# Values in pairs, and the causal mask moved into VectorE's maximum, in a fused image-and-attention kernel

## The diff under test

The causal mask of the queries' scores is no longer added by a matmul with the identity. VectorE adds a row of the mask and takes the maximum in one instruction per head (`tensor_tensor_reduce`), without the sign, which ScalarE's copy of the rows now puts in. The values of two groups go into one bank and are transposed together. The filters move from the end of TensorE's loop to behind the first pair of values. The values' weights and the maxima's parts are padded with zeros to 128. The DMA of the maxima's rows is issued by ScalarE. Waits and the order on ScalarE and VectorE follow.

```diff
-        ps_o = bank[:, 6, 0:S]
+        ps_o = bank[:, 6, :].rearrange("p (x s) -> p x s", x=2)
...
# SyncE's load_max_rows is dropped; ScalarE:
-                nc.scalar.copy(top_rows[:, :], ps_mt[0:PARTS * HALF, 0:S]).then_inc(mt_copied, 1)
+                nc.scalar.activation(top_rows[:, :], ps_mt[0:PARTS * HALF, 0:S], ACT.Copy, scale=-1.0).then_inc(mt_copied, 1)
+
+            def send_max_rows(n, hf):
+                act.wait_ge(mt_copied, 2 * n + hf + 1)
+                nc.scalar.dma_start(q_st[KQ:KM, n % 2, hf * HALF:(hf + 1) * HALF, :],
+                                    top_rows[:, :]).then_inc(row_in[hf], 16)
...
# VectorE: max_hi (max_lo alike, on ps_lo and mask_row[:, P:S])
-                nc.vector.tensor_reduce(top[:, 1, g // 2, :, g % 2], ps_hi, AX.X, ALU.max,
-                                        negate=True).then_inc(max_hi_done, 1)
+                for i in range(G):
+                    last = nc.vector.tensor_tensor_reduce(masked[:, 1, i, :], ps_hi[:, i, :], mask_row[:, :], 1.0, MASK,
+                                                          ALU.add, ALU.max, top[:, 1, g // 2, i, g % 2:g % 2 + 1])
+                last.then_inc(max_hi_done, 1)
...
-            def turn_values(n, g):
+            def turn_values(n, c):
+                dve.wait_ge(o_done, T * n + c + 1)
                 need(dve, attn_done, T * (n - 1) + c + 1)
-                nc.vector.transpose(u[:, c, x, :, :].rearrange("p q d -> p (q d)"), ps_o).then_inc(o_turned, 1)
+                nc.vector.transpose(u[:, c, :, :, :].rearrange("p x q d -> p (x q d)"),
+                                    ps_o.rearrange("p x s -> p (x s)")).then_inc(o_turned, 1)
...
# TensorE: hi_scores (lo_scores alike)
+                if g == 3:
+                    need(pe, abs_done, T * upto(n + 3))
                 for b in range(2):
                     for i in range(b * two, (b + 1) * two):
                         hh = head_of(g, i)
-                        nc.tensor.matmul(ps_hi[:, i, :], q[:, hh, P:S], k[:, hh, :],
-                                         start=(i == b * two), stop=False, skip_group_check=True)
-                    last = nc.tensor.matmul(ps_hi[:, b * two:(b + 1) * two, P:S], ident_bf[:, :],
-                                            mask_qk[:, 0:two, :], start=False, stop=True,
-                                            skip_group_check=True)
+                        last = nc.tensor.matmul(ps_hi[:, i, :], q[:, hh, P:S], k[:, hh, :],
+                                                start=(i == b * two), stop=(i == b * two + two - 1),
+                                                skip_group_check=True)
...
# TensorE: filters, and the order of the loop
-                need(pe, max_hi_done, NG * upto(n - 3))
+                need(pe, max_hi_done, NG * upto(n - 4) + (3 if live(n - 3) else 0))
...
-                    values(i - 1, 1)
+                    values(i - 1, 0)
+                if live(i + 3):
+                    filters(i + 3)
                 if live(i - 2):
                     project(i - 2)
...
-                if live(i - 1):
-                    values(i - 1, 2)
                 if i == 0:
                     pe.wait_ge(sign_ready, 1)
-                if live(i + 3):
-                    filters(i + 3)
...
# TensorE: padded operands
-                    last = nc.tensor.matmul(ps_v[:, t, :], c_t[DC:2 * DC, t * P:(t + 1) * P], w_v[DC:2 * DC, :],
+                    last = nc.tensor.matmul(ps_v[:, t, :], c_t[:, t * P:(t + 1) * P], w_v[:, :],
...
-                    last = nc.tensor.transpose(ps_mt[0:PARTS * HALF, t * P:(t + 1) * P],
-                                               top_parts[:, t, :, :].rearrange("p c h -> p (c h)"),
-                                               ident_bf[:, :])
+                    last = nc.tensor.transpose(ps_mt[:, t * P:(t + 1) * P], top_parts[:, t, :], ident_bf[:, :])
```

More of the change, by code:

```diff
@@ L93, in build @@
         ident_bf = sb("ident_bf", [P, P], BF16)
-        mask_qk = sb("mask_qk", [P, G, P], BF16)
+        mask_row = sb("mask_row", [P, S], BF16)
+        masked = sb("masked", [P, 2, G, S], BF16)
         mask_kq = sb("mask_kq", [P, G, P], BF16)
@@ L137, in build @@
         top_rest = sb("top_rest", [P, T, HALF])
-        top_parts = sb("top_parts", [P, T, PARTS, HALF], BF16)
+        top_parts = sb("top_parts", [P, T, P], BF16)
         top_rows = sb("top_rows", [PARTS * HALF, S], BF16)
@@ L313, in load_operands @@
                                      ).then_inc(st_in[n % 2][hf], 16)
[L315 to L318, removed]
             def store_z(n):
@@ L364, in _ @@
                     load_outputs()
-                if live(i - 1):
-                    load_max_rows(i - 1, 1)
                 if live(i + 1):
@@ L371, in _ @@
                     store_z(i - 3)
-                if live(i):
-                    load_max_rows(i, 0)
                 if live(i + 4):
@@ L402, in draw_masks @@
             def draw_masks():
-                pool.wait_ge(cleared, 6)
+                pool.wait_ge(cleared, 8)
                 for m in (ident, ident_bf):
@@ L406, in draw_masks @@
                                        pattern=[[-1, P]], channel_multiplier=1).then_inc(drawn, 1)
-                pool.affine_select(out=mask_qk[:, :, :], in_=mask_qk[:, :, :], compare_op=ALU.is_ge, fill=MASK,
-                                   base=0, pattern=[[0, G], [-1, P]], channel_multiplier=1).then_inc(drawn, 1)
+                pool.affine_select(out=mask_row[:, P:S], in_=mask_row[:, P:S], compare_op=ALU.is_ge, fill=MASK,
+                                   base=0, pattern=[[-1, P]], channel_multiplier=1).then_inc(drawn, 1)
                 pool.affine_select(out=mask_kq[:, :, :], in_=mask_kq[:, :, :], compare_op=ALU.is_ge, fill=MASK,
@@ L444, in cut_max @@
                 k = 2 * n + hf + 1
+                cuts = top_parts[:, :, 0:PARTS * HALF].rearrange("p t (c h) -> p t c h", c=PARTS)
                 half = top[:, :, hf, :, :].rearrange("p t i x -> p t (i x)")
@@ L448, in cut_max @@
                 need(pool, mt_done, k - 1)
-                pool.tensor_copy(top_parts[:, :, 0, :], half).then_inc(cut[0], 1)
+                pool.tensor_copy(cuts[:, :, 0, :], half).then_inc(cut[0], 1)
                 pool.wait_ge(cut[0], k)
-                pool.tensor_tensor(top_rest[:, :, :], half, top_parts[:, :, 0, :],
+                pool.tensor_tensor(top_rest[:, :, :], half, cuts[:, :, 0, :],
                                    ALU.subtract).then_inc(cut[1], 1)
                 pool.wait_ge(cut[1], k)
-                pool.tensor_copy(top_parts[:, :, 1, :], top_rest[:, :, :]).then_inc(cut[2], 1)
+                pool.tensor_copy(cuts[:, :, 1, :], top_rest[:, :, :]).then_inc(cut[2], 1)
                 pool.wait_ge(cut[2], k)
-                pool.tensor_tensor(top_parts[:, :, 2, :], top_rest[:, :, :], top_parts[:, :, 1, :],
+                pool.tensor_tensor(cuts[:, :, 2, :], top_rest[:, :, :], cuts[:, :, 1, :],
                                    ALU.subtract).then_inc(cut[3], 1)
@@ L477, in _ @@
             pool.memset(ident_bf[:, :], 0.0).then_inc(cleared, 1)
-            pool.memset(mask_qk[:, :, :], 0.0).then_inc(cleared, 1)
+            pool.memset(mask_row[:, :], 0.0).then_inc(cleared, 1)
             pool.memset(mask_kq[:, :, :], 0.0).then_inc(cleared, 1)
+            pool.memset(w_v[0:DC, :], 0.0).then_inc(cleared, 1)
+            pool.memset(top_parts[:, :, :], 0.0).then_inc(cleared, 1)
             draw_masks()
@@ L550, in copy_v @@
                 act.wait_ge(ones_set, 1)
-                need(act, o_done, NG * upto(n - V_RING))
+                need(act, o_done, T * upto(n - V_RING))
                 nc.scalar.copy(v_ring[:, n % V_RING, :, :, 0:DK],
@@ L563, in exp_first @@
                 act.wait_ge(k0_done, at + 1)
-                need(act, o_done, at - NG + 1)
+                need(act, o_done, T * (n - 1) + g // 2 + 1)
                 nc.scalar.activation(probs[:, g, :, 0:S], ps_k0, ACT.Exp, scale=SCALE).then_inc(exp0_done, 1)
@@ L587, in _ @@
                     copy_max_rows(i - 1, 1)
+                    send_max_rows(i - 1, 1)
                 if live(i - 3):
@@ L603, in _ @@
                     exp_second(i - 1, 2)
+                if live(i + 3):
+                    both_edges(i + 3)
                 if live(i):
                     copy_max_rows(i, 0)
+                    send_max_rows(i, 0)
                 if live(i + 2):
@@ L611, in _ @@
                     exp_second(i - 1, 3)
-                if live(i + 3):
-                    both_edges(i + 3)
                 if live(i + 2):
@@ L691, in max_hi @@
                 dve.wait_ge(hi_done, NG * n + g + 1)
-                nc.vector.tensor_reduce(top[:, 1, g // 2, :, g % 2], ps_hi, AX.X, ALU.max,
-                                        negate=True).then_inc(max_hi_done, 1)
+                need(dve, max_hi_done, NG * n + g)
+                for i in range(G):
```

(67 more changed lines are left out.)

## The computation

```python
# x: 16 images of 3 x 256 x 256
gray  = weighted sum of the channels
edge  = (|conv3x3(gray, scharr_x)| + |conv3x3(gray, scharr_y)|) / 2      # h: 16 x 256 x 256
n     = layernorm(h)
c_q, c_kv = n @ W_dq, n @ W_dkv                                         # 256 -> 64
Q, K, V   = c_q @ W_uq, c_kv @ W_uk, c_kv @ W_uv                        # 16 heads of 16
scores = Q K^T / 4, causal mask, softmax over the keys
h = h + (softmax @ V) @ W_o
h = h + layernorm(h) @ sign(W_ffn)^T
```

## The kernel as it stood

| | |
|---|---|
| time, median of 3 | 449.64 us (448.22 to 449.69) |
| profiled execution | 449.56 us, its span 447.3 us |
| TensorE matmul (PE) busy | 378.0 us, 85% |
| VectorE (DVE) busy | 266.8 us, 60%, 511 instructions |
| ScalarE (ACT) busy | 216.1 us, 48% |
| GpSimd (POOL) busy | 159.7 us, 36% |
| DMA of the maxima's rows, on the chain that ended last | 7% of the span |
| granted TensorE clock, mean | 0.973 |
| first maximum of one image to that of the next, settled stage | 201.29 to 224.73 us: 23.44 us |

### Its profile

The page is one execution under the profiler, slowest core; times in us unless marked ns, Lnnn a source line. Parts: engine busy times, 40 slices in busy tenths (PEclk is TensorE's granted clock), DMA queues, the critical chain, the costliest instruction groups (busy, mean ns, idle before and its releaser), DMA issues.

```text
span 447.3 us, 9812 instructions
## 1 busy us (share of the span) xinstructions
PE 378.0 (85%) x3652; PEld 263.5 (59%) x3652; DVE 266.8 (60%) x511; ACT 216.1 (48%) x353; POOL 159.7 (36%) x313
## 2 busy tenths in 40 slices
PE   0046667669997999999999999999999999999984
PEld 0023344446665676676666767676776767676653
DVE  1514453536766585757586776767676666676543
ACT  1024422526564565647364747473747464543530
POOL 8422241301525253535352525252434243321210
PEclk9999768969999999999999999999999999999999
DMA  4997495969486867769697868696656524452001
GB/s 121 230 206 169 129 222 159 230 157 225 117 226 160 236 154 222 186 173 234 174 208 185 195 199 203 187 216 188 153 173 166 165 74 135 138 162 69 4 23 48
DMA packets 72183, 74.03 MB, mean 165 GB/s; under 512 B 6378, under 2 KB 65994, under 8 KB 72138
## 3 DMA queue, kind: packets, MB, share of 16 engines
q1 hardware_dynamic: 72138, 73.42, 63.9%
HBM read 51.97 MB, written 21.04 MB: 163 GB/s over the span
## 4 chain that ended last, share of the span: by engine, by line
PE 64%; DMA 17%; SPq 8%; POOL 3%; issue 3%; DVE 2%; ACT 2%; DVEq 0%; ACTq 0%; POOLq 0%
PE bank L807 10%; DMA q_st<-top_rows 7%; PE bank L931 6%; PE bank L818 6%; PE bank L894 6%; DMA qk_parts<-parts 5%; PE bank L867 5%; SPq L310 5%; PE bank L833 3%; PE bank L843 3%; PE bank L852 3%; PE bank L911 3%; PE bank L896 3%; PE bank L913 3%; PE bank L869 3%
## 5 line engine op out<-in xcount | busy, mean ns | idle before, releaser
L692 DVE TENSOR_REDUCE top<-bank 128x4 f32<-128x1024 f32 x64 | 78.2, 1222 | 70.9 <-PE bank L869 70.8
L565 ACT ACTIVATE probs<-bank 128x1024 f32<-128x1024 f32 x64 | 65.5, 1024 | 33.3 <-PE bank L896 32.6
L894 PE MATMUL bank<-q_st,k_st 99*128 99x256 bf16 x256 | 46.5, 275 | 13.0 <-DMA q_st<-top_rows 12.8
L818 PE MATMUL bank<-rows,band 102*32 102x256 f32 x512 | 34.1, 411 | 25.3 <-DMA rows<-gray_padded 22.7
L867 PE MATMUL bank<-k_st,q_st 96*128 96x256 bf16 x256 | 47.2, 278 | 7.1 <-DMA k_st<-qk_parts 7.1
L685 DVE TENSOR_TENSOR rest<-bank,parts 128x512 f32<-128x512 f32 x32 | 20.6, 686 | 46.6 <-ACT parts L542 46.6
L463 POOL TENSOR_TENSOR attn<-u,recip 128x256 f32<-128x256 f32 x32 | 19.9, 620 | 70.2 <-DVE recip L708 70.2
L931 PE MATMUL bank<-probs,v_ring 128*32 128x256 f32 x512 | 41.3, 395 | 0.6 <-ACT probs L570 0.6
L697 DVE TENSOR_REDUCE top<-bank 128x4 f32<-128x512 f32 x64 | 41.2, 643 | 0.0
L519 ACT ACTIVATE edge<-bank 128x512 f32<-128x512 f32 x32 | 19.1, 597 | 45.1 <-PE bank L818 45.1
L818 PEld LDWEIGHTS bank<-rows,band 102*32 102x32 f32 x512 | 18.5, 117 | 37.7 <-issue 32.6
(11 more groups left out here) (89 smaller groups left out, 719.8 us busy)
## 6 DMA issues: line engine op xcount, KB each, us to landing
x_sb<-in_x SPq DMA_DIRECT2D x16, 768.0 KB, 7.3
rows<-gray_padded SPq DMA_DIRECT2D x48, 256.0 KB
qk_parts<-parts SPq DMA_DIRECT2D x16, 768.0 KB, 4.5
q_st<-qk_parts SPq DMA_DIRECT2D x96, 128.0 KB, 2.9
k_st<-qk_parts SPq DMA_DIRECT2D x96, 128.0 KB, 2.9
gray_padded<-gray SPq DMA_DIRECT2D x16, 258.0 KB, 3.4
out_dram<-z SPq DMA_DIRECT2D x16, 256.0 KB, 2.6
rows<-gray_padded SPq DMA_DIRECT2D x32, 24.0 KB
```

Source lines behind the costliest of these rows:

```text
L565: nc.scalar.activation(probs[:, g, :, 0:S], ps_k0, ACT.Exp, scale=SCALE).then_inc(exp0_done, 1)
L692: nc.vector.tensor_reduce(top[:, 1, g // 2, :, g % 2], ps_hi, AX.X, ALU.max, negate=True).then_inc(max_hi_done, 1)
L818: last = nc.tensor.matmul(ps_edge[b * RB:(b + 1) * RB, t, f, :], band[0:KC, f, :], rows[0:KC, n % 2, t * (P // RB) + b, :], start=True, st ...
L894: nc.tensor.matmul(ps_k0[:, i, :], k[:, hh, 0:P], q[:, hh, :], start=(i == b * two), stop=False, skip_group_check=True)
```

## On the chip

New time over old: 1.0202, so slower.

| | before | after |
|---|---|---|
| time, median | 449.66 us (448.22 to 450.91, 4 runs) | 458.42 us (457.49 to 460.49, 4 runs) |
| ratio, 95% interval | | 1.0202 (1.0152 to 1.0253): slower, by 1.5 to 2.5% |
| profiled execution, span | 449.56 us, 447.3 us | 460.49 us, 458.6 us |
| TensorE matmul busy | 378.0 us | 353.5 us |
| VectorE busy | 266.8 us, 511 instructions | 293.2 us, 1375 instructions |

What follows compares the result with a forecast made beforehand. TensorE was taken to bound the kernel before, a 23.4 us loop through the filters after. Written maxima add about 1.4 us per image, some 22 us over sixteen, less a few for earlier rows and start: 464 us, range 432 to 488.

Steps and rivals of the forecast that it cites:

- VectorE's short maxima: VectorE's written maxima: each further 0.05 us lengthens the loop by about 1.4 us per image, some 22 us for sixteen images.
- earlier rows and the start: Rows of maxima issued earlier, and the kernel's start: give back a few of the some 22 us.
- TensorE bounds the kernel and loses 1.76 us per image: Settled stage: TensorE busy 21.85 of 22.60 us; dropping the queries' mask matmuls saves 1.76 us per image.
- VectorE's price: VectorE, 32 short instructions for eight long: 3.8 us more per image, less 0.4 for merged transposes, before writing each maximum.
- The tight loop through the filters: Filters wait for the third maximum, then about 7 us of TensorE work before fourth scores; loop 23.4 us, no gain.
- The strongest way to the other side: VectorE's short maxima overlap almost fully, 0.3 us for 256 columns: loop near 21.4 us, kernel about 420; faster 0.27.

## Looking back

### Why the time was predicted nearly right, and for the wrong reason

**The main cause.** The changed kernel is 2.0% slower (458.4 against 449.7 us) because TensorE waits longer for the maxima's rows, the 12 KB that a DMA puts behind the queries before the key scores (the scores with the keys on the partitions) can use them: 31.4 us in all, before 12.8. With the rows left out of the key scores, so that nothing waits for them, the changed kernel took 438.4 and the kernel before 437.6 us: without this wait the two are equal.

The waits grew because the new order leaves TensorE less work between the transposes that feed the rows and the key scores that need them. For the first half of the heads 4.0 us are left of 7.3: the filters now stand ahead of the transposes, and one group's values behind the key scores. Where TensorE waited for these rows, they came 4.3 to 7.2 us after the transposes began. With only the first half's rows moved ahead of the filters the kernel took 445.8 us, 0.5 to 0.9% faster than before. For the second half 5.1 us are left of 6.1 to 6.2, and its waits are the larger part, 15.1 of the 24.8 us between 110 and 380 us; no run gave that work back. The first half's waits are not the whole: with the rows issued by SyncE again they fell from 9.7 to 2.6 us in that stretch, with the mask put back into a matmul to 2.5, and the kernel still took 460.0 and 458.5 us. What goes with the time in these traces is the second half's waits: 13.8 to 15.9 us in the three kernels near 459 us, 11.1 with the first half's rows moved, 10.9 with the mask alone in the kernel before, and 4.8 in that kernel itself. How the loss divides between the two halves was not settled by a run.

Part of the price is the clock. Between 110 and 380 us TensorE was granted 1.00 before and 0.96 after. In one image with idle stretches of 1.74 and 3.18 us it was granted 0.57 and 0.60 on average for some 4 us behind each, averages over the levels of 1.2 and 2.4 GHz, and 20.57 us of TensorE's work became 23.47. The Trainium skill ("TensorE: Matmul & The Clock Gate", Part 1: The HAM clock gate) says that the clock is set to one of two levels by how busy TensorE has been; the trace agrees with a lower clock behind these two stretches. But not behind each: after 2.06 us of idle time at 188.56 us, and after 2.26 us at 140.93 in the kernel before, it stayed at 1.00.

**Luck in the number.** The predicted 464 us are 22 us more for VectorE's short maxima, less some 8 us for earlier rows and the start. Neither came: without the waits for the rows the kernel grew by 0.8 us (438.4 against 437.6), an undisturbed image by 0.3 and not by 1.4, and the waits cost 20.0 us where they had cost 11.6, by the times with and without them. The two misses had opposite signs, so that the time came out within 6 us is luck. The 23.44 us per image from which the prediction starts also hold 0.62 us of wait for the rows (at 210.23 us); an undisturbed image took 22.66.

**TensorE bounds the kernel and loses 1.76 us per image: right, but worth nothing.** TensorE's busy time fell from 378.0 to 353.5 us, in an undisturbed image from 22.53 to 20.57. But such an image took 22.95 us after and 22.66 before: the time became waits.

**VectorE's price: the term that was mis-sized.** The prediction took four 256-wide maxima at 1.7 us and four 128-wide at 1.1, from the pair of additions of z, 3.8 us more per image, and expected another 0.05 us for each written maximum. Measured were 1.46 and 0.91 us with the written maximum in them, so the four groups of an image cost 2.1 us more than with the reductions of 1.21 and 0.63 (4 x (0.25 + 0.28)). The Trainium skill ("VectorE: DVE Perf Modes", Two Vector instructions with no wait between them) says that an instruction that also writes out its accumulator is two instructions; the trace shows the second, 0.08 us, but beside the next maximum.

**The tight loop through the filters: right in kind, not the cause.** The prediction let the filters wait for the third maximum and made a loop of it that sets the time. In an undisturbed image the filters did wait 1.20 us, while VectorE was still behind with the gray sums and the sum of z. The predicted loop of 23.4 us, lengthened to some 24.8 by the written maxima, was built on the wrong prices; the image took 22.95. The mask in the maximum is not what made the kernel slower: as the only change on the kernel before it took 451.9 us (ratio 1.002, by all executions 1.009), and with the mask put back into a matmul the changed kernel took 458.5 us.

**The step that failed: "the earlier rows of maxima and the start give back a few".** The prediction took the rows' earlier issue for a small gain. Instead the waits for them rose from 12.8 to 31.4 us, and without these waits nothing of the loss is left (438.4 against 437.6 us). The trace of before had the warning: the transfer already stood in the chain with 7% of the span, and the change moved work out from between the transposes and the key scores. The queue is not the reason: with the rows issued by SyncE again and all else as changed the kernel took 460.0 us. The Trainium skill ("DMA: Bandwidth & Descriptors", Issuing engines are not separate DMA queues) says that transfers issued by different engines interleave on the same 16 DMA engines; no run here shows the interleaving itself. The second half's rows took 5.87 us in one image from ScalarE's queue and 5.4 to 5.6 from SyncE's, but the first half's landed within 3.5 us from SyncE and took up to 6.5 from ScalarE.

**The strongest way to the other side** was named as cheap maxima, about 0.3 us each, giving a loop of 21.4 us per image and a kernel of 420 us. They came at 0.345 us from start to start, and the kernel still got slower. Even without the wait for the rows it took 438.4 us, and 436.4 us when VectorE took the third maximum early: the filters' wait of 11.5 us went and waits for loads came. What sets the 22.9 us of an image there (SyncE's issues and the transfers, by the chain of waits) stays open. Pairs of values and padding were not tried by themselves.

### What to carry to other kernels

When work is moved in one engine's order, measure for every transfer on a round trip how much work of that engine is left between the instruction that feeds it and the one that needs it, and hold that against the time to landing under load. Here work taken away inside such a room was worth nothing, and work moved out of it turned into waits. Do it for every such trip: here both halves of the rows lost room, and the one that lost less had the larger waits. On an engine that is 97% busy, find the next loop before pricing a saving: here the mask alone took some 23 us (378.0 less 354.7) off TensorE's busy time and won nothing.

### What the runs showed of the hardware

- A transfer of 12 KB from one place on the chip to another, where TensorE waited for it between 110 and 380 us, landed 3.5 to 7.7 us after its issue from ScalarE's queue in the changed kernel, and 4.5 to 7.5 us from SyncE's in the kernel before, while operands and images were loaded beside it (DMA share 0.68 and 0.70).
- A mask-and-maximum of 256 columns took 0.345 us from start to start, one of 128 columns 0.21 us, each with its accumulator read of 0.08 us beside the next one.
- Issuing the rows occupied ScalarE's queue for 0.73 us, and ScalarE stood idle for 0.86 us around it before its next copy (206.66 and 235.18 us).
- The lower clock followed idle stretches of 1.74 and 3.18 us in one image, but not those of 2.06 us in another (188.56 us) and 2.26 us in the kernel before (140.93 us).
